# An adaLN block: attention output product from rounded parts, first group in halves, three key/value banks, seam reordered

**Profiler page.** One profiled execution on the slowest core, in us unless ns is written; L12 is line 12 of the kernel. 1 busy time (PEld: TensorE's weight loads), 2 busy tenths in 40 slices (PEclk: granted clock), 3 DMA queues, 4 the chain that ended last, 5 costly groups with the idle time before them and its releaser, 6 DMA issues.

```text
span 193.1 us, 3469 instructions; the slowest of 8 cores (188.1 to 193.1 us)
## 1 busy us (share of the span) xinstructions
PE 172.0 (89%) x1197; PEld 130.8 (68%) x1197; DVE 140.1 (73%) x349; ACT 101.3 (52%) x205; POOL 113.3 (59%) x160
## 2 busy tenths in 40 slices
PE   2989889999969998999989989698599999999784
PEld 2973555644757854578868868565488887888663
DVE  0479898873778672475877887797598899867871
ACT  2226979789868674362756365415134534333420
POOL 5397462698277846032474897568586876443540
PEclk9999999999996999999999999969969999999999
DMA  5999950000000000000000000000000000000010
GB/s 104 249 301 305 329 194 8 0 0 2 0 0 3 0 3 0 0 3 2 0 5 0 3 0 3 0 0 0 0 2 31 2 27 27 3 27 27 0 54 31
DMA packets 6677, 8.43 MB, mean 44 GB/s; under 512 B 514, under 2 KB 5506, under 8 KB 6660
## 3 DMA queue, kind: packets, MB, share of 16 engines
q1 hardware_dynamic: 6512, 8.19, 14.2%
q10 hardware_dynamic: 148, 0.01, 0.1%
HBM read 7.16 MB, written 1.05 MB: 42 GB/s over the span
## 4 chain that ended last, share of the span: by engine, by line
PE 48%; DVE 22%; ACT 10%; issue 9%; POOL 6%; DMA 3%; ACTq 0%; POOLq 0%; DVEq 0%
PE banks L985 14%; PE banks L1008 7%; PE banks L844 4%; PE banks L871 4%; PE banks L958 3%; DMA brow<-kv_bias 3%; PE banks L896 3%; PE banks L887 2%; ACT ex L617 2%; PE banks L919 2%; ACT ex L622 2%; DVE f_h L1295 2%; DVE f_hmax L1302 2%; POOL rstd L371 2%; ACT f_h L704 2%
## 5 line engine op out<-in xcount | busy, mean ns | idle before, releaser
L985 PE MATMUL banks<-guH,f_xqTH 128*128 128x512 f32 (+1 forms) x48 | 19.4, 404 | 3.2 <-DVE hqTL L1254 2.2
L427 POOL TENSOR_SCALAR_AFFINE_SELECT sT<-sT 128x1024 f32<-128x1024 f32 x8 | 8.8, 1095 | 18.1 <-ACT sT L657 18.0
L985 PE MATMUL banks<-guH,f_xqTL 128*128 128x512 f32 (+1 forms) x48 | 18.9, 393 | 0.0
L985 PE MATMUL banks<-guL,f_xqTH 128*128 128x512 f32 (+1 forms) x48 | 18.8, 391 | 0.0
L1008 PE MATMUL banks<-wdH,hqTH 128*128 128x256 f32 (+1 forms) x48 | 15.6, 324 | 1.8 <-DVE hqTL L1251 1.8
L813 PE MATMUL banks<-wqkv,hT 128*128 128x512 f32 x32 | 15.6, 609 | 1.2 <-ACT banks L599 0.9
L844 PE MATMUL banks<-hT,wqkv 128*128 128x512 f32 x32 | 15.1, 605 | 1.0 <-DVE phiT L1161 0.9
L460 POOL TENSOR_TENSOR f_ha<-f_ha,f_hnsc 128x704 f32<-128x704 f32 (+2 forms) x10 | 11.4, 1149 | 7.3 <-DVE f_ha L1288 7.0
L473 POOL TENSOR_TENSOR f_hv<-f_h,f_hr 128x704 f32<-128x704 f32 (+2 forms) x10 | 11.5, 1149 | 7.2 <-DVE f_hr L1308 7.2
L704 ACT ACTIVATE f_h<-banks 128x704 f32<-128x704 f32 x8 | 6.1, 758 | 17.3 <-PE banks L985 17.3
L1161 DVE SCALAR_TENSOR_TENSOR phiT<-banks,bqk,ex 128x512 f32<-128x512 f32 x8 | 6.0, 751 | 11.6 <-ACT ex L622 11.6
(11 more groups left out here) (172 smaller groups left out, 508.5 us busy)
## 6 DMA issues: line engine op xcount, KB each, us to landing
phiT<-x_first SPq DMA_DIRECT2D x2, 512.0 KB, 8.1
X<-x_own SPq DMA_DIRECT2D x2, 512.0 KB, 11.9
wmod_sb<-wmod SPq DMA_DIRECT2D x1, 1024.0 KB, 13.0
out<-X SPq DMA_DIRECT2D x8, 128.0 KB, 1.7
raw_d<-w_down SPq DMA_DIRECT2D x1, 704.0 KB, 11.4
raw_gu<-w_gate SPq DMA_DIRECT2D x1, 640.0 KB, 10.6
raw_gu<-w_up SPq DMA_DIRECT2D x1, 640.0 KB, 10.9
wmod_sb<-wmod SPq DMA_DIRECT2D x1, 512.0 KB, 7.8
```

Of the source, the lines that this page charges most:

```text
L427: nc.gpsimd.affine_select(out=b, in_=b, compare_op=ALU.is_ge, fill=0.0, base=0, pattern=[[0, HPC], [1, P]], channel_multiplier=-1).then_in ...
L985: last = nc.tensor.matmul(banks[:, 3 * p + piece, 0:w], x[:, p, kc, :], g[:, kc, lo:lo + w], start=(n == 0), stop=(n == len(products) - 1))
```

**Old kernel.**

- time, median of 3 (range): 193.18 us (193.07 to 195.5)
- the profiled execution's own time: 194.89 us
- its span, slowest core (5): 193.1 us
- spans of the 8 cores: 188.1 to 193.1 us
- TensorE busy: 172.0 us (89%)
- VectorE busy: 140.1 us (73%)
- GpSimd busy: 113.3 us (59%)
- ScalarE busy: 101.3 us (52%)

**Computes.**

```python
mod = (silu(c) @ wmod).reshape(4, 6, 1, 256)           # sa, ca, ga, sb, cb, gb
ga, gb = (sign(g) * max(abs(g), 0.25) for g in (ga, gb))
h = layernorm(x) * (1 + ca) + sa
x = x + ga * (linear_attention(h) @ Wo.T + bo)
h = layernorm(x) * (1 + cb) + sb
x = x + gb * fp4_linear(silu(fp4_linear(h, w_gate)) * fp4_linear(h, w_up), w_down)
# linear_attention: 16 heads of 16; q, k = elu(.) + 1; out = q @ cumsum(k v^T) / (q . cumsum(k) + 1e-6)
# fp4_linear: both operands quantized in blocks of 16 along the contraction
```

**Change tried.**

1. The attention's output product used one f32 pair of operands (two matmuls a tile). It now uses rounded high and low parts of both (float32r), six matmuls; ScalarE writes the high part, VectorE subtracts for the low one, and the weights' parts are made once by ScalarE and GpSimd.
2. The state product leaves the transposed numerators (four f32 matmuls, by padded rows) and is added token-wise behind the numerators' transposes (two f32 matmuls of 136 columns).
3. The first group of x is loaded, normed, transposed and modulated in two halves; bank 2 becomes a third key/value bank; add_state runs a slot later for past tiles. Small bias steps move between GpSimd, VectorE and ScalarE; the warm-up matmuls wait for one memset and not for the constants.
4. At the seam the x transpose of feed-forward tile 1 goes ahead of the first gate/up product, with its high and low parts; the last output product goes behind the second gate/up product; VectorE's attention work goes behind its feed-forward work in slot 17; nmr of the second norm moves from VectorE to GpSimd.

```diff
-BIAS_FROM = 2
-WARM_UP, KEEP_WARM = 16, {"mod": 2, "xT1": 3}
+BIAS_FROM, KV_BANKS = 2, 3
+WARM_UP, KEEP_WARM = 20, {"mod": 2, "xT": 3}
...
 def numerators(t):
-                for j in range(SETS):
-                    nc.tensor.matmul(numT[:, j, :], state[:, u % 2, j].rearrange("p r e -> p (r e)"),
-                                     phiT[:, par, j * RG // HPC, k * P:(k + 1) * P],
-                                     start=(j == 0), stop=False, skip_group_check=True)
...
 def numerators_by_token(t):
                 for j in range(SETS):
-                    last = nc.tensor.transpose(b[:, j * P:(j + 1) * P], numT_sb[:, j, :], ident[:])
+                    nc.tensor.matmul(b[:, j * P:(j + 1) * P], numT_sb[:, j, :], ident[:], is_transpose=True,
+                                     start=(j == 0), stop=False, skip_group_check=True)
+                pe.wait_ge(S["state_ready"], u + 1)
+                for ch in range(DC):
+                    last = nc.tensor.matmul(numer[:, HPC * ch:HPC * (ch + 1), 0:VE], phi_of(t)[:, ch, :],
+                                            state[:, u % 2, ch].rearrange("p h e -> p (h e)"),
+                                            start=False, stop=(ch == DC - 1), skip_group_check=True)
...
+            def output_product(t):
+                u = t - PAST
+                b = take(BANK[("y", t)], (S["x1_ready"], u + 1))
+                pe.wait_ge(S["mergedTH_ready"], u + 1)
+                if u == 0:
+                    pe.wait_ge(W["wo_ready"], 1)
+                products = [(m, w, ch) for m, w in ((mergedTH, woH), (mergedTH, woL), (mergedTL, woH)) for ch in range(DC)]
+                for n, (m, w, ch) in enumerate(products):
+                    if n == 2 * DC:
+                        pe.wait_ge(S["mergedTL_ready"], u + 1)
+                    last = nc.tensor.matmul(b[:, 0:D], m[:, u % 2, ch, :], w[:, ch, :],
+                                            start=(n == 0), stop=(n == len(products) - 1))
+                last.then_inc(S["y_ready"], 1)
...
 TensorE, attention(s):
+                if s == 0:
+                    for ch in range(DC):
+                        first_front(ch, 1)
...
-                if 1 <= s < TILES:
+                if 2 <= s <= PAST:
+                    add_state(s - 2)
+                if PAST <= s < TILES:
                     add_state(s - 1)
-                if is_own(s - 2):
...
-                    for ch in range(DC):
-                        last = nc.tensor.matmul(b[:, 0:D], mergedT[:, u2 % 2, ch, :], woT[:, ch, :],
-                                                start=(ch == 0), stop=(ch == DC - 1))
-                    last.then_inc(S["y_ready"], 1)
+                if is_own(s - 2) and s <= FFN_SLOT:
+                    output_product(s - 2)
...
 TensorE, feed_forward(T):
+                if T == 0:
+                    turn_x(1)
                 if there(0):
...
+                if T == 1:
+                    output_product(TILES - 1)
+                if there(1) and T != 0:
+                    turn_x(T + 1)
...
 VectorE:
+            def merged_low(t):
+                u = t - PAST
+                b = work("mT", t)[:, 0:D]
+                dve.wait_ge(S["mergedTH_ready"], u + 1)
+                nc.vector.tensor_tensor(mergedTL[:, u % 2].rearrange("p c n -> p (c n)"), b,
+                                        mergedTH[:, u % 2].rearrange("p c n -> p (c n)"), ALU.subtract).then_inc(S["mergedTL_ready"], 1)
...
-                    nc.vector.scalar_tensor_tensor(out=nmr1[:, two], in0=mv1[:, :, 0], scalar=-1.0, in1=rstd1[:, two],
-                                                   op0=ALU.mult, op1=ALU.mult).then_inc(S["nmr1_ready"], 1)
...
+                if T == 0:
+                    dve.wait_ge(F["xTH"], 2)
+                    nc.vector.tensor_tensor(xqTL[:, 1], xT_ps[1], xqTH[:, 1], ALU.subtract).then_inc(F["xTL"], 1)
...
-                if s >= 0:
+                if s >= 0 and s != FFN_SLOT + 1:
                     attention(s)
...
+                    if s == FFN_SLOT + 1:
+                        merged_low(TILES - 1)
                     feed_forward(s - FFN_SLOT)
+                if s == FFN_SLOT + 1:
+                    attention(s)
...
 GpSimd, attention(s), ahead of its mask:
+                if is_own(s - 3) and (s - 3) % 2:
+                    n = (s - 3 - PAST) // 2
+                    two = slice(2 * n, 2 * n + 2)
+                    pool.wait_ge(S["var1_ready"], n + 1)
+                    nc.gpsimd.tensor_tensor(rstd1[:, two], var_eps1[:], mhalf[:, 0:2], ALU.pow).then_inc(S["rstd1_ready"], 1)
+                    pool.wait_ge(S["rstd1_ready"], n + 1)
+                    nc.gpsimd.tensor_tensor(nmr1[:, two], nmean1[:], rstd1[:, two], ALU.mult).then_inc(S["nmr1_ready"], 1)
```

More of the change, by code:

```diff
@@ L105, in work_banks @@
     bank, turn = {}, 0
-    start = [("mod",), ("front", 0, "xT0"), ("front", 0, "xT1"), ("bias",)]
-    late = {3: [("gain",)], 4: [("rows", 0)], 5: [("rows", 1)]}
+    start = [("mod",), ("front", 0, "xT0", 0), ("front", 0, "xT1", 0), ("bias",), ("front", 0, "xT0", 1), ("front", 0, "xT1", 1)]
+    late = {4: [("rows", 0)], 5: [("rows", 1)], 6: [("gain",)]}
     order = {-1: start}
@@ L122, in work_banks @@
         for job in order[s]:
-            if job[0] == "kv":
-                bank[job] = job[1] % 2
+            if job[0] in ("kv", "bias"):
+                bank[job] = job[1] % KV_BANKS if job[0] == "kv" else BIAS_FROM
                 continue
@@ L155, in adaln_block @@
         wqkv = sb("wqkv", [P, DC, 3 * D])
-        woT = sb("woT", [P, DC, D])
+        woH, woL = (sb(n, [P, DC, D], F32R) for n in ("woH", "woL"))
         gabo = sb("gabo", [P, D])
@@ L177, in adaln_block @@
         sT = sb("sT", [P, 2, HEADS, P])
-        state = sb("state", [P, 2, SETS, RG, RW])
+        state = sb("state", [P, 2, DC, HPC, VE])
         numT_sb = sb("numT_sb", [P, SETS, P])
@@ L216, in adaln_block @@
         hs = sb("f_hs", [P, FF])
+        hqTH, hqTL = (sb(n, [P, 2, FC, P], F32R) for n in ("hqTH", "hqTL"))
         f_xn, xc, h2 = sb("f_xn", [P, 2, D]), sb("f_xc", [P, 2, D]), sb("f_h2", [P, 4, D])
@@ L316, in load_gu @@
                 sp.dma_start(raw_gu[0:FL, FC * m + FC - 1, :], w[(FC - 1) * P:FF, :]).then_inc(in_gu[m], 16)
-            load_x(0)
+            for half in range(2):
+                two = slice(2 * half, 2 * half + 2)
+                sp.dma_start(x_past[:, two, :], x_tiles[0][:, two, :]).then_inc((in_first, in_x[0])[half], 16)
             sp.dma_start(wmod_sb[:, :, 0:2 * D], wmod[:, 0:2 * D].rearrange("(j p) d -> p j d", p=P)).then_inc(in_mod[0], 16)
@@ L717, in _ @@
             biases_high()
-            modulate(0, 0)
+            biases()
+            first_modulate(0)
             exponential_ahead()
@@ L824, in past_projection, with first_front @@
                     nc.tensor.matmul(b, onesR[:], kvb_parts[:], start=True, stop=True).then_inc(W["kvb_full"], 1)
+            def first_front(ch, half):
+                b = take(BANK[("front", 0, f"xT{ch}", half)], (of_half("hT_ready", half), DC))
+                if half == 0:
+                    pe.wait_ge(W["consts"], 7)
+                for k in range(2):
+                    pe.wait_ge(S["xn_ready"], 2 * half + k + 1)
+                    last = nc.tensor.transpose(b[:, k * P:(k + 1) * P], xn[:, 2 * half + k, ch * P:(ch + 1) * P], ident[:])
+                last.then_inc(of_half("xT_ready", half), 1)
             def front(g, job):
@@ L829, in front @@
                     ch = int(job[2])
-                    b = take(bank, (S["hT_ready"], 2 * g + (ch + 1 if g else DC)))
-                    if g == 0:
-                        pe.wait_ge(W["consts"], 7)
+                    b = take(bank, (S["hT_ready"], 2 * g + ch + 1))
                     for k in range(GT):
@@ L964, in attention, with turn_x @@
                     front(g, job)
+            def turn_x(T):
+                p = T % 2
+                if T < 2:
+                    take(3 * p, None)
+                pe.wait_ge(F["xq"], T + 1)
+                after(pe, F["h"], made(T - 2))
+                for ch in range(DC):
+                    last = nc.tensor.transpose(xT_ps[p][:, ch, :], xq[:, p, ch * P:(ch + 1) * P], ident[:])
+                last.then_inc(F["xT"], 1)
             def feed_forward(T):
@@ L987, in feed_forward @@
                     last.then_inc(F["gu"], 1)
-                if there(1):
-                    p = (T + 1) % 2
-                    if T + 1 < 2:
-                        take(3 * p, None)
-                    pe.wait_ge(F["xq"], T + 2)
-                    after(pe, F["h"], made(T - 1))
-                    for ch in range(DC):
-                        last = nc.tensor.transpose(xT_ps[p][:, ch, :], xq[:, p, ch * P:(ch + 1) * P], ident[:])
-                    last.then_inc(F["xT"], 1)
+                if T == 1:
+                    output_product(TILES - 1)
+                if there(1) and T != 0:
+                    turn_x(T + 1)
```

(33 more changed lines are left out.)

189 lines of the change are left out of this document (109 added, 80 removed).

**Predicted.** The prediction took TensorE to bound the own tiles' attention, but not the seam to the feed-forward. It summed 193.2 - 3.5 (attention) - 3.5 (seam) - 0.5 (head) + 1 (VectorE subtraction) = 186.7 us, range 183.5 to 190.2.

**After the run.** The kernel now needs 2.8% more time.

| | before | after |
|---|---|---|
| time, median | 194.48 us (193.07 to 195.5, 5 runs) | 200.06 us (199.98 to 211.48, 5 runs) |
| ratio | | 1.0281, 95% interval 1.022 to 1.0343 |
| profiled execution's own time, span | 194.89, 193.1 us | 200.03, 198.0 us |
| spans of the 8 cores | 188.1 to 193.1 us | 194.9 to 198.0 us |
| TensorE's mean granted clock | 0.973 to 1.000 | 0.957 to 0.974 |

The change made the kernel 2.8% slower; 186.7 us had been forecast.

What follows compares the result with a forecast made beforehand.

Steps and rivals of the forecast that it cites:

- TensorE sets the end in the attention slots: Own tiles' attention: TensorE was said to set the end, busy 9.97 of the 10 us from 90 to 100 us.
- 0.52 us a slot of removed matmuls is 3.5 us: Attention slots: state product minus 0.42 us, output product minus 0.1; about 3.5 us over eight tiles, six or seven TensorE-bound.
- the 9.97 of 10 us busy in one window: Attention, 90 to 100 us: the TensorE busy time given as evidence that TensorE sets the end there.
- The subtraction on VectorE costs 1 us: Attention slots: an added VectorE subtraction of about 0.4 us a tile, for which about 1 us was taken back.
- the second product comes 3.5 us sooner: Seam: with tile 1's x transpose ahead, the second gate/up product can follow the first; 3.5 us of idle go.
- the third keeps that: Seam: the third gate/up product still waits for tile 0's quantization, so 3.5 us in all was credited, not more.
- the line at 139.23 us: Seam, kernel before: read as the third gate/up product's start, behind the second norm's small steps and first tile's quantization.
- the forecast's own rival: Attention slots and tile 0's quantization: VectorE sets the pace, gains become only waits, time near 191 us; no separate chance given.
- The head saves 0.5 us: Kernel's start: the head in halves with a third bank was to start attention perhaps 0.5 us sooner.
- The strongest way to the other side: The forecast's strongest way to no gain: VectorE paces attention slots and tile 0's quantization, near 191 us; no separate chance given.

**Why the prediction was wrong.**

The main cause of the slowdown: the change took work off TensorE where TensorE waited for others, and put new work on the engines it waited for, so the new waits, with the half clock behind them, cost more than the matmuls gave back. There are three places. Between VectorE's third and fourth causal mask (one an own tile; +4.5 us) GpSimd's gain steps and weight subtraction stand ahead of the parts that ScalarE waits for, while the state product no longer fills the hole. Up to the first gate/up product (+1.2 us) the output product waits for the subtraction of its low part. Between the second and third gate/up product (+3.9 us) a PSUM bank, of those that TensorE writes its results to, is freed late.

Each piece was put back in the changed kernel, whose core span (the median of its cores' spans) is 196.5 us (the kernel before: 191.3). With f32 output products it is 192.9, the largest single step; with the state product in its old place 193.85; with the gain steps and the subtraction moved on GpSimd 193.85; with two banks exchanged 195.15, and with these last two together 192.6. These overlap, and they do account for the loss: with both products, the bank and the gain steps put back, and the rest of the change kept, the kernel takes 191.89 us against 195.8 before, a ratio of 0.983.

**TensorE sets the end in the attention slots, so 0.52 us a slot of removed matmuls is 3.5 us: wrong, the first step that failed.** The sizes of the products were nearly right: the state product went from 0.89 to 0.48 us, the output product from 0.86 us to 0.72 or 0.93 us where its six matmuls run through. But where they wait in their middle for VectorE's low part they take 1.4 to 2.0 us, and the slots did not shrink by what was removed. The two stretches behind the fourth causal mask, in us, show that the two changes undo each other:

| kernel | fourth to eighth mask | from there to the end of the first gate/up product |
|---|---|---|
| before | 27.75 | 11.16 |
| changed, both products, bank and gain steps put back | 27.32 | 11.12 |
| changed, state product put back: parts only | 26.86 | 11.45 |
| changed, f32 output product: moved state product only | 26.81 | 10.77 |
| changed: both | 27.30 | 12.39 |

The bank and the gain steps move neither stretch by more than 0.01 us. So the parts alone take 0.1 us off the two together and the moved state product 0.9 us; both at once add 1.3. TensorE's waits show how. The state product had stood between the transposes that the low part is made from and the output product. Without it TensorE gets there before VectorE and waits 4 times, 2.3 us in all; with the state product back these become one wait of 0.3 to 0.4 us. And even alone the moved state product gives 0.5 us in four slots, where 4 times 0.42 us had been counted: before, the slot's chain had already run through VectorE's normalization in two slots, and the 9.97 of 10 us busy in one window was taken for all slots (9.54 and 9.11 in the next two).

**The subtraction on VectorE costs 1 us: mis-sized.** With the parts taken out, all else as changed, the core span is 3.6 us less. The forecast priced one operation a tile on VectorE and not what makes the weights' parts: 0.65 us on ScalarE and 1.58 us on GpSimd in slots 8 and 9. With four gain steps, 1.4 us of work, moved there as well, ScalarE's wait for the gate/up weights' low part grew from 1.77 to 4.38 us, and TensorE behind it. The kernel before with the parts alone took 199.99 us against 195.68, a ratio of 1.0269. But there the loss lies between the third and fourth mask (1.7 us) and between the first and second gate/up product (3.5 us), where the last subtraction stands behind other work in an order that the changed kernel does not have; so it does not size the parts in the change.

**At the seam the second product comes 3.5 us sooner, and the third keeps that: the first half mis-sized, the second lost.** The second gate/up product follows the first directly: from the end of one to the end of the other 5.24 us in place of 7.62, so 2.4 us. Not all of the 3.5 us had been idle. TensorE did an output product in between, and its waits were 1.54 and 0.48 us (core 5 before). The third product was misread too: the line at 139.23 us is the last six of its eighteen matmuls, which waited for VectorE's hidden low part; the first had started at 134.33 us, and tile 0's quantization had held TensorE up ahead of it by 0.19 us on this core and 1.72 on another:

```profile
125.04 1.10 PE L958 MATMUL banks<-woT,mergedT 128*128 128x256 f32 x4 [1.54 <-ACT mergedT L664]
126.61 0.66 PE L985 MATMUL banks<-guH,f_xqTH 128*128 128x512 f32 x1 [0.48 <-DVE f_xqTL L1299]
...
134.33 0.50 PE L985 MATMUL banks<-guH,f_xqTH 128*128 128x512 f32 x1 [0.51 <-DVE f_xqTL L1299]
...
139.23 0.50 PE L985 MATMUL banks<-guH,f_xqTH 128*128 128x512 f32 x1 [2.18 <-DVE hqTL L1254]
```

After the change the third product ends 12.84 us after the second and not 8.92. The last tile's output product was in bank 6, which the first hidden transposes need, and the addition that frees this bank had gone behind VectorE's feed-forward work of its slot: TensorE waits 6.0 us there. The forecast asked what the third product's data wait for and not what its bank waits for. With only the banks of two jobs exchanged, the stretch takes 9.85 us, but a wait of 3.7 us stays, for tile 0's quantization. So even then the third product ends 15.1 us after the first in place of 16.5: of the 2.4 us won at the second product 1.45 arrive at the third, and the rest became a wait, as the forecast's own rival had it.

**The head saves 0.5 us: nothing came.** The first own mask starts at 58.81 us against 58.63. In the trace after, VectorE stands idle for 2.79 us, up to 17.54 us, for the second half's transposes, which TensorE has behind the first key/value product; its statistics and weight scales, which pace this stage, wait behind that. This was read, not tried.

**The clock was left out of the sum.** The mean time at half clock rose from 1.7 to 5.9 us between 50 and 90 us and from 1.3 to 6.8 us at the seam. Behind waits of 2.2 and 2.0 us, eight matmuls took 5.91 us that had taken 3.71 (core 0 after, core 5 before); after the 6.0 us wait the third gate/up product took 5.50 us and the first, at full clock (2.4 GHz), 3.87. This is 2.2 us in the first place and 1.6 in the second. The Trainium skill says in "TensorE: Matmul & The Clock Gate", section "HAM oscillation — how this bites in real kernels", that waits between groups of matmuls, there for a DMA, let the clock fall to half, so that the next group starts cold; the traces here agree, with the 5.91 us in place of 3.71. The strongest way to the other side, VectorE as the new pace with a time near 191 us, named the right engine at two of the places, but it had no new waits and no clock in it.

What is not settled: why the stretch from the third to the fourth mask still takes 15.17 us with all four pieces put back, against 14.19 before, and whether the parts would pay with the low part's subtraction further ahead in VectorE's order.

**What to carry to other kernels.**

Before removing work from the busiest engine, find for each piece what ends the wait right behind it. A product that stands between a transpose and its consumer hides the time in which another engine copies the transposed values out of PSUM, and without it the engine idles: here four waits, 2.3 us in all. Two removals that gain alone can lose together (0.1 and 0.9 us gained alone, 1.3 us lost together), so price them as a pair. When a job is moved behind others in one engine's order, list every buffer that it frees, PSUM banks above all, and who takes them next. A wait that a trace puts down to the bank can hide a second one behind it: of 6.0 us here, 3.7 stayed when the bank was free. Splitting an operand in parts has to be priced by all that makes the parts, on every engine and at the slot where they are made, and not by the matmuls.

**What the runs showed that was not expected.**

- A job's place can be worth more than its length: four padded f32 products (0.89 us) ahead of the numerators were better than two (0.48 us) behind them, by 2.65 us of span. With f32 output products in both kernels, and the bank and gain steps put right, it was 1.8 us (188.6 against 190.4), nearly all between the third and fourth mask (15.17 against 17.38 us), where TensorE waited.
- In the changed kernel one or two waits of 2.0 to 2.2 us, with about 1.5 us of matmuls between them, stood ahead of a fall of the clock to its lower level (1.2 GHz) on all eight cores, for 3.4 us on two and 6.8 us on six of them. With GpSimd's steps moved, all eight cores had the same waits as each other (0.6 and 2.1 us): on four the clock fell and on four it did not, and the stretch took 15.9 or up to 18.8 us.
- Six float32r products of 256 columns took 0.93 us in one slot and 0.72 us in another where they ran through; two f32 products took 0.86 us before and 0.91 us with the product put back. By these, at most 0.2 us a tile was to be gained from the matmuls themselves.
